# First block of a cross-attention kernel: token scores in 32 columns by head pairs, tile 0 scored among the last heads, norms by channel halves, constant products in idle waits

## The chip, the cores and the metric

The kernel runs on one core of one Trainium2 chip. The metric is the device time of one execution in microseconds. Its engines are TensorE (PE, with its weight loads PEld), VectorE (DVE), ScalarE (ACT), GpSimd (POOL) and SyncE (SP), which issues the transfers.

## What is computed

Eight sequences of 56 tokens (448 tokens, 256 channels) pass two cross-attention layers over a context of 1500 tokens, then an MLP, then a third attention over the same context (the "audio" attention). The part that the change touches, cut from the reference:

```python
def _layer_norm(x, scale, offset):
    mu = jnp.mean(x, axis=-1, keepdims=True)
    var = jnp.var(x, axis=-1, keepdims=True)
    return (x - mu) * jax.lax.rsqrt(var + LN_EPS) * scale + offset
def _cross_attention(q_in, kv_in, wq, bq, wk, bk, wv, bv, wo, bo, bias_k, bias_v):   # H 16 heads, K 128
    qh = (q_in @ wq + bq).reshape(b, q_len, H, K)
    kh = (kv_in @ wk + bk).reshape(b, t, H, K)
    kh = jnp.concatenate([kh, jnp.broadcast_to(bias_k, (b, 1, H, K))], axis=1)
    ...
    weights = jax.nn.softmax(logits, axis=-1)
    return ctx @ wo + bo
x = res + _cross_attention(_layer_norm(x, ...), xf_1, ...)
x = res + _cross_attention(_layer_norm(x, ...), xf_2, ...)
h = _layer_norm(x, ln_mlp_scale, ln_mlp_offset)
x = x + jax.nn.gelu(h @ w_fc1 + b_fc1, approximate=False) @ w_fc2 + b_fc2
```

The appended key `bias_k` is one more context position. The kernel calls it the token, and its logit the token score.

## The kernel before

Every float32 operand of a large product is split into a high and a low float16 part, made by ACT (high) and DVE (low), and each product is three matmuls (high by high, high by low, low by high: `mm3`, `PASSES`). All order is written out by hand: each engine has its own instruction list, and semaphores join them. Each engine takes its own list strictly as written.

**Layer norm** (`layer_norm(n)`). PE sums the channels with a constant matrix `dmean` (1/256), DVE subtracts the mean (`xc`), ACT squares both channel halves (`sq`), DVE adds the halves, PE sums them (`var`), ACT takes the root, DVE the reciprocal, PE spreads it over the partitions (`rs`), DVE scales (`xn`), ACT and DVE write the high and the low part of `hT`, half by half.

**Query projection** (`query_projection(l)`, 16 heads). On PE a head is `query(h)` (six matmuls from `hT` into a bank TB), a token score (three matmuls with 16 columns of `bkm` into bank M) and the product through the keys, `through_keys(h)` (six matmuls, one bank for each channel half). PE runs `query(h + 2)` ahead of `through_keys(h)`. ACT and DVE follow with three things for each head, in this order on both: the head's query (`hring`, ACT L1112, semaphore `q_hi`; DVE L1337, `q_lo`), a piece of a later weight (`weights_high` L1103, `weights_low` L1332; heads 0 to 11 only), and the two halves of the **previous** head's key product (ACT L1121, DVE L1351, `qp_lo`). So the query of head h stands on ACT behind the key product of head h - 2.

**Attention** (`attention(l)`). The rows (head, query) of a batch are 7 tiles of 128, 56 tiles in a layer. `scores(x)` is 18 matmuls into three banks and one matmul that adds the token score (`tokrow`, brought by two transfers from `tok_hl`); DVE takes the maxima, ACT the exponentials, the result is split, transposed by transfers, and `weigh(x - 2)` is 36 matmuls. Scores and weighing take turns on PE.

**POOL** splits the context (`split`) and once for each layer spreads the token's value over the heads (`spread_values`, L704), in layer 0 behind batch 0, in layer 1 behind batch 1.

**MLP** (`mlp`). Among the third norm and the MLP stand `unit`s, pieces of the audio keys and values (six matmuls each). Behind the norm ACT loads the Gelu table, and ACT and DVE make unit 6, 7, 8 and four weight pieces ahead of the first hidden chunk.

In a trace's rows `SC` is the memory of the six banks S, TB and M, `prob` also holds `hring`, and `core` holds weights, `hT`, context and probabilities. L730 is the helper that issues nearly every matmul.

Of the kernel before, what the change touches and what calls it, by code (L numbers as in the profile page):

```python
# [17 lines left out]
ALU = mybir.AluOpType  # L18
# [8 lines left out]
P = 128  # L27
DC = D // P
# [62 lines left out]
def build(nc, x_t, ctx_nat, ctx_t, ctx_p, mask, pack, vrows, gate, wq, wk, wv, wo, wkv2, wq2, wo2, w1, w2, scratch, out):  # L91
    es = ExitStack()
    with es:
# [24 lines left out]
        bkm = core[:, at:at + 2 * 2 * H * H // 2].bitcast(F16).rearrange("p (l i h g) -> p l i h g", l=2, i=2, h=H)  # L118
# [52 lines left out]
        tok_hl = small[0:H, 0:NQ].bitcast(F16).rearrange("p (s n) -> p s n", s=2)  # L171
# [51 lines left out]
        QB = [S[0], S[1], PV[0], PV[1]]  # L223
        rs = S[0][:, 8:8 + NQ]


        in_x = sem("in_x")
        in_gate = sem("in_gate")
# [104 lines left out]
        sq_part = sem("sq_part")  # L333
# [47 lines left out]
        LN_UNITS = [[0, 1], [2, 3], [4, 5], [6, 7, 8]]  # L381
# [54 lines left out]

        def width(c):

            return LAST if c == NT - 1 else P
# [5 lines left out]
        def _(sp):  # L445
# [31 lines left out]
            def token_row(l, b):  # L477

                g = B * l + b
                if g > 1:  # L480
                    sp.wait_ge(score_ready, 3 * RT * (g - 1))
                sp.wait_ge(tok_ready, l + 1)
                for i in range(2):
                    sp.dma_start(tokrow[i:i + 1, b % 2, :].rearrange("p (h q) -> p h q", h=H),
                                 tok_hl[:, i, b * Q:(b + 1) * Q]).then_inc(tokrow_full[b % 2], 16)
# [128 lines left out]
        def _(pool):  # L614
# [7 lines left out]

            nc.gpsimd.memset(one[:, :], 1.0)
# [3 lines left out]
            nc.gpsimd.memset(dmean[:, :], 1.0 / D)  # L627
# [10 lines left out]
            for l in range(2):  # L638
                for i in range(2):
                    src = bkd16[:, l, i, :].unsqueeze(2).broadcast_to([P, H, H])  # L640
                    ins = nc.gpsimd.affine_select(out=bkm[:, l, i, :, :], in_=src, compare_op=ALU.is_equal, fill=0.0,
# [57 lines left out]
            def spread_values(l):  # L699

                pool.wait_ge(bvd_ready, 1)
                if l > 0:
                    pool.wait_ge(ah_mm, H * l)
                nc.gpsimd.tensor_tensor(bvm[:, :, :], bvd16[:, l, :].unsqueeze(1).broadcast_to([P, H, P]),  # L704
                                        onehot[:, :].unsqueeze(2).broadcast_to([P, H, P]), ALU.mult).then_inc(bvm_ready, 1)

            for g in range(2 * B):
                split(g, False)
                split(g, True)
                if g == 0:  # L710
                    spread_values(0)
                if g == B + 1:
                    spread_values(1)
# [14 lines left out]
        def _(pe):  # L728
# [3 lines left out]
            def layer_norm(n, x_count, fill=lambda at: None):  # L732
                if n == 0:
                    pe.wait_ge(const_ready, 1)
                    pe.wait_ge(in_x, 16)
                else:
                    pe.wait_ge(x_ready, x_count)
                for c in range(DC):
                    ins = mm(S[2][:, 0:NQ], dmean[:, :], xT[:, c, :], c == 0, c == DC - 1)
                ins.then_inc(mean_ready, 1)  # L740
                fill(0)
                pe.wait_ge(sq_ready, n + 1)

                for j in range(NQ // QP):
                    ins = mm(S[0][0:QP, j:j + 1], sq[:, 0, j * QP:(j + 1) * QP], dmean[:, 0:1], True, True)
                ins.then_inc(var_ready, 1)
                fill(1)

                pe.wait_ge(rs_ready, n + 1)
# [4 lines left out]
                fill(2)  # L754

# [11 lines left out]

            def query_projection(l):
                def query(h):
                    if l > 0 or h >= 2:  # L770
                        pe.wait_ge(q_lo, H * l + h - 1)
                    j = h % HPC
                    for c in range(DC):
                        w = weights_in(W_Q[l] + h // HPC * 2, c).rearrange("p s (c n) -> p s c n", c=DC)
                        if h == 0:
                            pe.wait_ge(h_ready, DC * l + c + 1)
# [4 lines left out]
                def through_keys(h):  # L781
                    w = weights_in(W_Q[l] + h // HPC * 2 + 1).rearrange("p s (j n) -> p s j n", j=HPC)
                    pe.wait_ge(q_lo, H * l + h + 1)
                    q = lambda i: hring[:, h % 4, i, :]
                    if l == 0 and h == 0:
                        pe.wait_ge(const_ready, 4)
                    ins = mm3(M[0:H, 0:NQ], lambda i: bkm[:, l, i, h, :], q, h == 0, h == H - 1)
                    if h == H - 1:
                        ins.then_inc(tok_scores, 1)
                    for c in range(DC):  # L790
# [3 lines left out]
                        ins = mm3(QB[n % 4][:, 0:NQ], lambda i: w[:, i, h % HPC, c * P:(c + 1) * P], q, True, True)  # L794
# [954 lines left out]
```

## Time and profile before

| what | value |
|---|---|
| time, median of 3 runs (range) | 1497.91 us (1496.62 to 1499.87) |
| the profiled execution | 1499.85 us, of which the span of instructions is 1497.90 us |
| busy | PE 95%, DVE 68%, ACT 56%, POOL 35% |
| mean granted TensorE clock | 0.992 |

The busy shares are averages over stages. The stages are, in order: norm and query projection of layer 0 (to 75.6 us), attention 0 (to 509 us), output projection (to 557 us), norm and query projection of layer 1 (to 620 us), attention 1, output projection (to 1104 us), norm and MLP (to 1158 us), audio attention (to the end).

### The profile page before, as it was taken

The numbers are of one execution on the slowest core, as the hardware profiler recorded it, in microseconds if no ns is written. First come the engines' busy times: TensorE is split into PE (matmuls) and PEld (weight loads), VectorE is DVE, ScalarE is ACT, GpSimd is POOL, SyncE is SP. The second block draws the span as 40 slices with busy tenths as digits, with TensorE's granted clock in tenths as the row PEclk, the third lists the DMA queues.
The fourth block names the chain that finished last, engine by engine and source line by source line (L and its number), as shares of the span: only waits on it lengthen the run. The fifth ranks groups of instructions, "written<-read, shape, count | busy, mean of one in ns | idle before, by whom it ended". The sixth has DMA issues, their size and how long they took to land.

```text
span 1497.9 us, 24514 instructions
## 1 busy us (share of the span) xinstructions
PE 1420.7 (95%) x9106; PEld 878.5 (59%) x9106; DVE 1023.4 (68%) x2094; ACT 831.4 (56%) x1437; POOL 517.9 (35%) x459
## 2 busy tenths in 40 slices
PE   7899999999999998999999999999988899999986
PEld 3356666666666643466666666666544455555554
DVE  5855555555555656676666566665655999999996
ACT  4555444555445545545544555444544677777773
POOL 4623334335235100053433433530011555555500
PEclk9999999999999999999999999999999999999999
DMA  5189899889898730299988989988622799999997
GB/s 206 53 176 201 175 181 184 166 179 186 165 176 182 141 129 29 52 216 194 182 174 179 186 163 175 194 163 152 183 50 43 139 221 215 208 210 223 212 188 143
DMA packets 670770, 246.88 MB, mean 165 GB/s; under 512 B 643404, under 2 KB 644924, under 8 KB 670652
## 3 DMA queue, kind: packets, MB, share of 16 engines
q1 hardware_dynamic: 670652, 245.32, 80.4%
q8 instruction: 73, 1.20, 0.3%
q14 instruction: 45, 0.37, 0.1%
HBM read 85.28 MB, written 0.52 MB: 57 GB/s over the span
## 4 chain that ended last, share of the span: by engine, by line
PE 75%; DVE 16%; ACT 4%; issue 3%; DMA 2%; SPq 1%; ACTq 0%; DVEq 0%
PE SC L730 41%; PE PV L730 34%; DVE qc L1443 4%; DVE prob L1425 3%; DVE core L1484 3%; DVE core L1476 1%; DVE core L1332 1%; ACT prob L1135 1%; ACT core L1144 1%; DMA core<-qc 1%; DVE mx L1418 1%; DMA core<-in_wv_dram 0%; ACT core L1186 0%; DMA core<-core 0%; DVE std L1492 0%
## 5 line engine op out<-in xcount | busy, mean ns | idle before, releaser
L730 PE MATMUL PV<-core 128*128 128x256 f16 (+1 forms) x4800 | 541.6, 271 | 7.8 <-issue 3.5
L730 PEld LDWEIGHTS PV<-core 128*128 128x128 f16 x4800 | 461.3, 98 | 75.8 <-issue 6.8
L1135 ACT ACTIVATE prob<-SC,core 128x500 f32<-128x500 f32 x336 | 223.9, 675 | 420.5 <-DVE core L1449 420.5
L730 PE MATMUL SC<-ctxT,qc 128*128 128x500 f16 x2016 | 443.1, 374 | 2.6 <-DVE qc L1351 2.6
L1418 DVE TENSOR_REDUCE mx<-SC 128x1 f32<-128x500 f32 x336 | 224.7, 669 | 297.1 <-PE SC L730 297.1
L730 PEld LDWEIGHTS SC<-ctxT,qc 128*128 128x128 f16 x2016 | 196.0, 97 | 209.9 <-DVE qc L1351 3.5
L663 POOL CAST ctxT<-stage 128x750 f16<-128x750 f32 x64 | 68.5, 1070 | 461.9 <-PE SC L730 247.4
L1476 DVE SCALAR_TENSOR_TENSOR core<-prob,core 128x1500 f16<-128x1500 f32 x112 | 196.4, 1753 | 23.7 <-ACT core L1144 23.7
L1144 ACT ACTIVATE core<-prob 128x1500 f16<-128x1500 f32 x112 | 162.7, 1453 | 3.5
L730 PE MATMUL SC<-ctxT 128*128 128x512 f16 x576 | 137.2, 382 | 11.2 <-DVE core L1484 11.1
L730 PE MATMUL SC<-qc 128*128 128x512 f16 x480 | 113.3, 380 | 19.7 <-DVE mx L1425 19.6
L663 POOL CAST core<-stage 128x768 f16<-128x768 f32 x64 | 67.4, 1054 | 143.1 <-DMA stage<-in_ctx_nat_dram 138.5
L1193 ACT ACTIVATE prob<-prob,mx 128x1500 f32<-128x1500 f32 x56 | 86.6, 1546 | 50.9 <-DVE mx L1425 50.7
L683 POOL CAST ctxT<-stage 128x768 f16<-128x768 f32 x32 | 27.9, 871 | 243.7 <-PE SC L730 147.8
L1443 DVE SCALAR_TENSOR_TENSOR qc<-prob,rsc,qc 128x1500 f16<-128x1500 f32 x56 | 108.3, 1933 | 1.6 <-ACT qc L1202 1.6
L665 POOL TENSOR_TENSOR core<-stage,core 128x768 f16<-128x768 f32 x64 | 105.2, 1644 | 5.1
L665 POOL TENSOR_TENSOR ctxT<-stage,ctxT 128x750 f16<-128x750 f32 x64 | 102.3, 1598 | 5.1
L730 PEld LDWEIGHTS SC<-ctxT 128*128 128x128 f16 x576 | 55.2, 98 | 80.4 <-DVE core L1484 18.6
L1202 ACT ACTIVATE qc<-prob,rsc 128x1500 f16<-128x1500 f32 x56 | 86.3, 1541 | 22.6 <-DVE rsc L1434 22.5
L1425 DVE CUSTOM_DVE_ANT_0 prob<-SC,rowbuf 128x1500 f32<-128x1500 f32 x56 | 95.8, 1711 | 1.9 <-PE SC L730 1.3
L1484 DVE SCALAR_TENSOR_TENSOR core<-SC,rstd,core 128x256 f16<-128x256 f32 x192 | 83.3, 476 | 19.8 <-ACT core L1186 19.8
L695 POOL TENSOR_SCALAR qc<-qc,hm 128x112 f16<-128x112 f16 x112 | 80.2, 736 | 31.9 <-DVE qc L1665 21.1
(140 smaller groups left out, 1303.6 us busy)
## 6 DMA issues: line engine op xcount, KB each, us to landing
stage<-in_ctx_nat_dram SPq DMA_DIRECT2D x64, 384.0 KB, 4.0
stage<-in_ctx_t_dram SPq DMA_DIRECT2D x64, 375.0 KB, 3.4
stage<-in_ctx_p_dram SPq DMA_DIRECT2D x32, 384.0 KB, 3.9
core<-in_wq_dram SPq DMA_DIRECT2D x8, 512.0 KB, 3.7
core<-in_wk_dram SPq DMA_DIRECT2D x8, 512.0 KB, 4.2
core<-in_wv_dram SPq DMA_DIRECT2D x8, 512.0 KB, 5.4
core<-in_wo_dram SPq DMA_DIRECT2D x8, 512.0 KB, 5.8
core<-core SPq DMA_TRANSPOSE x224, 3.9
```

Source lines behind the costliest of these rows:

```text
L663: nc.gpsimd.tensor_copy(hi, src).then_inc(split_hi, 1)
L665: nc.gpsimd.tensor_tensor(lo, src, hi, ALU.subtract).then_inc(stage_free, 1)
L730: return nc.tensor.matmul(o, a, c, start=start, stop=stop, skip_group_check=skip)
L1135: nc.scalar.activation(prob[:, i, c * CW:c * CW + w], SETS[i][c][:, 0:w], ACT.Exp, bias=nmax[:, i, :], accum_out=sum3[:, i, c:c + 1]).then ...
L1144: nc.scalar.activation(ph[:, i, 0:T], prob[:, i, 0:T], ACT.Copy, scale=UP).then_inc(ph_hi, 1)
L1193: nc.scalar.activation(prob[:, i, 0:T], prob[:, i, 0:T], ACT.Exp, scale=-1.0, bias=mx3[:, i, 0:1], accum_out=sum3[:, i, 0:1]).then_inc(as_ ...
L1202: nc.scalar.activation(aph[:, i, 0:T], prob[:, i, 0:T], ACT.Copy, scale=rsc[:, y % 4, 1:2]).then_inc(aph_hi, 1)
L1418: nc.vector.tensor_reduce(mx3[:, t % 2, c:c + 1], SETS[t % 2][c][:, 0:w], AX_X, ALU.max)\
L1425: nc.vector.tensor_tensor_reduce(out=prob[:, i, 0:T], in0=scores_of(y), in1=maskb[:, b % 2, :], scale=1.0, scalar=3.0e38, op0=ALU.add, op1 ...
L1443: nc.vector.scalar_tensor_tensor(aph[:, i, TC:TC + T], prob[:, i, 0:T], rsc[:, y % 4, 1:2], aph[:, i, 0:T], ALU.mult, ALU.subtract).then_i ...
L1476: nc.vector.scalar_tensor_tensor(ph[:, i, TC:TC + T], prob[:, i, 0:T], UP, ph[:, i, 0:T], ALU.mult, ALU.subtract).then_inc(ph_lo, 1)
L1484: ins = nc.vector.scalar_tensor_tensor(lo[:, i, :, :], src[:, i, :, :], rstd[:, n:n + 1], hi[:, i, :, :], ALU.mult, ALU.subtract)
```

## The change

- **Token scores.** High and low of `bkm` stand side by side as 32 columns, so a head's token score is two matmuls instead of three. They are issued for two heads at once, ahead of the even head's key product, when both heads' `hring` is there (`q_lo` of the odd head). The sum has four rows, so `token_row` issues four transfers instead of two.
- **Tile 0.** Its three chunks of scores go ahead of `through_keys(14)`, ahead of `through_keys(15)` and behind it; the token part of ACT and DVE goes ahead of head 14's key product. Tile 1's maxima go ahead of tile 0's low part on DVE.
- **Norms.** `xc`, squares and variance by halves; DVE copies and adds the two 112x4 sums instead of the 128x448 add. The first product (`first_product`, also for the MLP) starts with the high part. The output's halves are waited for one by one (`wo_half`, `f2_half`).
- **Constant products.** `keep_clock(n)` issues n products of `dmean` with itself: 10 at the start, 4, 2 and 5 in norm 0; 3, 5, 2 and 4 around norm 1.
- **Elsewhere.** `spread_values` is four pieces, behind batch 2 of each layer. Two of layer 0's four early weight pieces move into the norm's second fill, with the scaling of the biases. In the MLP unit 8 goes behind hidden chunk 1, the table load behind unit 7, and the four weight pieces go one to each of chunks 0 to 3.

```diff
             def spread_values(l):
...
-                nc.gpsimd.tensor_tensor(bvm[:, :, :], bvd16[:, l, :].unsqueeze(1).broadcast_to([P, H, P]),
-                                        onehot[:, :].unsqueeze(2).broadcast_to([P, H, P]), ALU.mult).then_inc(bvm_ready, 1)
+                for h in range(0, H, HPC):
+                    ins = nc.gpsimd.tensor_tensor(bvm[:, h:h + HPC, :], bvd16[:, l, :].unsqueeze(1).broadcast_to([P, HPC, P]),
+                                                  onehot[:, h:h + HPC].unsqueeze(2).broadcast_to([P, HPC, P]), ALU.mult)
+                ins.then_inc(bvm_ready, 1)
...
-                if g == 0:
-                    spread_values(0)
-                if g == B + 1:
-                    spread_values(1)
+                if g % B == 2:
+                    spread_values(g // B)
...
+            def keep_clock(count):
+
+                for _ in range(count):
+                    mm(TB[1][:, 0:P], dmean[:, :], dmean[:, :], True, True)
...
+            def first_product(o, n, chunk, width):
+
+                for c in range(DC):
+                    w = weights_in(chunk, c).rearrange("p s (c n) -> p s c n", c=DC)
+                    pe.wait_ge(h_hi, DC * n + c + 1)
+                    for i in range(2):
+                        mm(o, w[:, i, c, 0:width], hT[:, 0, c, :], c == 0 and i == 0, False)
+                for c in range(DC):
+                    w = weights_in(chunk, c).rearrange("p s (c n) -> p s c n", c=DC)
+                    pe.wait_ge(h_ready, DC * n + c + 1)
+                    ins = mm(o, w[:, 0, c, 0:width], hT[:, 1, c, :], False, c == DC - 1)
+                return ins
...
                 def through_keys(h):
                     w = weights_in(W_Q[l] + h // HPC * 2 + 1).rearrange("p s (j n) -> p s j n", j=HPC)
-                    pe.wait_ge(q_lo, H * l + h + 1)
                     q = lambda i: hring[:, h % 4, i, :]
-                    if l == 0 and h == 0:
-                        pe.wait_ge(const_ready, 4)
-                    ins = mm3(M[0:H, 0:NQ], lambda i: bkm[:, l, i, h, :], q, h == 0, h == H - 1)
-                    if h == H - 1:
-                        ins.then_inc(tok_scores, 1)
+                    if h % 2 == 0:
+                        pe.wait_ge(q_lo, H * l + h + 2)
+                        token_score(h)
+                        token_score(h + 1)
...
                 for h in range(H):
                     if h + 2 < H:
                         query(h + 2)
+                    if h >= H - 2:
+                        pe.wait_ge(qp_lo, DC * (H * l + H - 4) + h - (H - 2) + 1)
+                        scores(l, 0, h - (H - 2))
                     through_keys(h)
-
-            def scores(l, x):
+                scores(l, 0, NB - 1)
...
-            layer_norm(0, 0)
+            pe.wait_ge(mean_const, 1)
+            keep_clock(10)
+            layer_norm(0, lambda at: keep_clock((4, 2, 5)[at]))
             query_projection(0)
             attention(0)
             output_projection(0)
-            layer_norm(1, DC)
+            keep_clock(3)
+            layer_norm(1, lambda at: keep_clock((5, 2, 4)[at]))
...
             def ln_units(at):
-                if at == 2:
-                    table(ACT.Gelu)
                 for n in LN_UNITS[at + 1]:
                     unit_high(n, None)
-                if at == 2:
-                    for i in range(4, 8):
-                        weights_high(2 * W_M + i)
             layer_norm(2, ln_units)
+            table(ACT.Gelu)
             for f in range(FC):
...
+                if f == 1:
+                    unit_high(FIRST_MLP_UNIT, None)
...
+                if f < 4:
+                    weights_high(2 * W_M + 4 + f)
```

On PE, two heads in the middle of a query projection: `SC<-core` is a query, `16x448` or `32x448` a token score, and the rows of six from `prob,core` at 128x448 are key products. Before:

```order
L730 MATMUL SC<-core 128x448 x6
L730 MATMUL SC<-prob,core 16x448 x3
L730 MATMUL SC<-prob,core 128x448 x6
L730 MATMUL SC<-core 128x448 x6
L730 MATMUL SC<-prob,core 16x448 x3
L730 MATMUL PV<-prob,core 128x448 x6
```

And now:

```order
L742 MATMUL SC<-core 128x448 x6
L742 MATMUL SC<-prob,core 32x448 x4
L742 MATMUL SC<-prob,core 128x448 x6
L742 MATMUL SC<-core 128x448 x6
L742 MATMUL PV<-prob,core 128x448 x6
```

The second head's token score moved ahead of the first head's key product, with its wait for the second head's `q_lo`.

On PE at the end of a query projection, where `SC<-ctxT,qc` are scores and `one,rowbuf` the token part of a tile. Before:

```order
L730 MATMUL SC<-prob,core 16x448 x3
L730 MATMUL SC<-prob,core 128x448 x6
L730 MATMUL SC<-prob,core 16x448 x3
L730 MATMUL PV<-prob,core 128x448 x6
L730 MATMUL SC<-ctxT,qc 128x500 x18
L730 MATMUL SC<-one,rowbuf 128x1
```

And now:

```order
L742 MATMUL SC<-ctxT,qc 128x500 x6
L742 MATMUL SC<-prob,core 32x448 x4
L742 MATMUL SC<-prob,core 128x448 x6
L742 MATMUL SC<-ctxT,qc 128x500 x6
L742 MATMUL PV<-prob,core 128x448 x6
L742 MATMUL SC<-ctxT,qc 128x500 x6
L742 MATMUL SC<-one,rowbuf 128x1
```

Two of tile 0's three chunks moved ahead of the last two heads' key products.

On ACT from the third norm's `hT` on, where `SC,rstd` are units, `core<-core` weight pieces and `prob<-SC,pk` the Gelu of a hidden chunk. Before:

```order
L1092 ACTIVATE core<-prob,pk 128x448 x2
L1075 ACT_TABLE_LOAD
L1075 ACTIVATE warm<-epsc 128x1
L1186 ACTIVATE core<-SC,rstd 128x2x4x64 x3
L1103 ACTIVATE core<-core 128x512 x4
L1286 ACTIVATE prob<-SC,pk 128x448 x2
```

And now:

```order
L1149 ACTIVATE core<-prob,pk 128x448 x2
L1245 ACTIVATE core<-SC,rstd 128x2x4x64 x2
L1133 ACT_TABLE_LOAD
L1133 ACTIVATE warm<-epsc 128x1
L1341 ACTIVATE prob<-SC,pk 128x448
L1160 ACTIVATE core<-core 128x512
L1341 ACTIVATE prob<-SC,pk 128x448
L1245 ACTIVATE core<-SC,rstd 128x2x4x64 x2
L1160 ACTIVATE core<-core 128x512
```

The first Gelu moved ahead of unit 8 and of the four weight pieces.

## Rows read from the trace of the kernel before

**Rows 1.** Stretches: us, busy of PE, PEld, DVE, ACT, POOL, then PEclk, DMA share, GB/s

```profile
105.67:501.00 395.33, 395.33 (x2804) 269.71 (x2803) 226.25 (x520) 199.78 (x410) 145.95 (x112) 1.00 0.90 179
501.00:558.60 57.60, 52.63 (x320) 30.54 (x318) 33.28 (x58) 27.81 (x50) 7.24 (x6) 1.00 0.53 133
558.60:567.90 9.30, 3.88 (x20) 2.53 (x21) 4.06 (x9) 2.63 (x5) 0.00 (x0) 0.87 0.00 0
1162.00:1498.00 336.00, 301.01 (x1753) 170.93 (x1751) 313.34 (x556) 243.63 (x272) 142.27 (x160) 0.98 1.03 196
...
53.40:54.50 1.10, 1.10 (x4) 0.43 (x5) 1.10 (x1) 0.00 (x0) 1.10 (x2) 0.52 0.00 0
```

**Rows 2.** Timeline, layer 1's heads: start, us, engine, line, operation, [idle before]

```profile
596.93 1.30 PE L730 MATMUL SC<-core 128*128 128x448 f16 x6
...
600.26 1.31 PE L730 MATMUL SC<-core 128*128 128x448 f16 x6
...
609.39 1.30 PE L730 MATMUL SC<-core 128*128 128x448 f16 x6
610.62 1.98 PE L730 MATMUL SC<-prob,core 128*16 128x448 f16 x9
612.43 1.30 PE L730 MATMUL SC<-core 128*128 128x448 f16 x6
...
610.03 0.63 ACT L1112 ACTIVATE prob<-SC,pk 128x448 f16<-128x448 f32 x1
...
610.71 0.68 DVE L1337 SCALAR_TENSOR_TENSOR prob<-SC,pk,prob 128x448 f16<-128x448 f32 x1
```

**Rows 3.** Timeline, layer 0's heads, and a wait in its output projection

```profile
40.84 1.37 DVE L1332 SCALAR_TENSOR_TENSOR core<-core 128x512 f16<-128x512 f32 x1
...
47.54 3.61 POOL L704 TENSOR_TENSOR core<-core,onehot 128x2048 f16<-128x2048 f16 x1
...
53.40 2.42 PE L730 MATMUL SC<-core 128*128 128x448 f16 x6 [3.04 <-DVE prob L1337]
...
58.09 1.30 PE L730 MATMUL SC<-core 128*128 128x448 f16 x6
...
511.39 3.56 PE L730 MATMUL SC<-qc,core 128*128 128x448 f16 x18 [2.01 <-DVE core L1332]
```

**Rows 4.** DVE's weight pieces, the line L1332: ns min/median/max, first and last start

```profile
L1332 DVE SCALAR_TENSOR_TENSOR core<-core x72: 626/682/3608, 10.2 to 1128.9; 128x512 f16<-128x512 f32 x72
```

**Rows 5.** Timeline of PE, first tiles of attention 1 and attention 0

```profile
620.88 3.97 PE L730 MATMUL SC<-ctxT,qc 128*128 128x500 f16 x18 [1.30 <-DVE qc L1351]
625.19 0.18 PE L730 MATMUL SC<-one,rowbuf 128*128 128x1 f16 x1 [0.34 <-DMA rowbuf<-small]
...
658.59 1.58 PE L730 MATMUL PV<-core 128*128 128x256 f16 x13 [0.90 <-DVE core L1366]
...
97.76 4.11 PE L730 MATMUL PV<-core 128*128 128x256 f16 x36 [1.02 <-DMA core<-core]
```

**Rows 6.** Timeline of PE, norms 0 and 1 and the first heads

```profile
4.51 3.33 PE L730 MATMUL SC<-xT,dmean 128*128 128x448 f32 x4 [4.51 <-DMA xT<-in_x_t_dram]
...
19.03 4.80 PE L730 MATMUL SC<-core 128*128 128x448 f16 x15 [0.57 <-DVE core L1324]
...
558.66 1.77 PE L730 MATMUL SC<-xT,dmean 128*128 128x448 f32 x4 [1.25 <-DVE xT L1589]
...
567.90 5.70 PE L730 MATMUL SC<-core 128*128 128x448 f16 x18 [2.29 <-DVE core L1324]
```

**Rows 7.** Timeline of PE, from the third norm into the MLP

```profile
1123.18 1.47 PE L730 MATMUL SC<-ctxT 128*128 128x512 f16 x6 [3.10 <-DVE core L1484]
...
1128.12 1.30 PE L730 MATMUL SC<-core 128*128 128x448 f16 x6 [1.20 <-ACT prob L1286]
1131.45 1.84 PE L730 MATMUL PV<-prob,core 128*128 128x448 f16 x6 [2.04 <-DVE prob L1644]
1133.10 2.63 PE L730 MATMUL SC<-ctxT 128*128 128x512 f16 x6
```

More of the change, by code:

```diff
@@ L332, in build @@
         rs_row = sem("rs_row")
-        sq_part = sem("sq_part")
         q_hi = sem("q_hi")
@@ L482, in token_row @@
                 sp.wait_ge(tok_ready, l + 1)
[L483 to L485 removed]
+                for n in range(4):
+                    part, i = divmod(n, 2)
+                    sp.dma_start(tokrow[n:n + 1, b % 2, :].rearrange("p (h q) -> p h q", h=H),
+                                 tok_hl[part * H:(part + 1) * H, i, b * Q:(b + 1) * Q]).then_inc(tokrow_full[b % 2], 16)
             def mask_load(b):
@@ L741, in layer_norm @@
                 fill(0)
[L742 to L746, printed above, removed]
+                if n == 2:
+                    pe.wait_ge(ob_ready, 1)
+                for c in range(DC):
+                    pe.wait_ge(sq_ready, DC * n + c + 1)
+                    for j in range(NQ // QP):
+                        ins = mm(VAR[c][0:QP, j:j + 1], sq[:, c, j * QP:(j + 1) * QP], dmean[:, 0:1], True, True)
+                    ins.then_inc(var_ready, 1)
                 fill(1)
+                if n == 0:
+                    pe.wait_ge(const_ready, 1)
                 pe.wait_ge(rs_ready, n + 1)
@@ L812, in scores @@
                     pe.wait_ge(stage_free, 8 * g + 4)
-                for c in range(NB):
+                for c in range(NB) if only is None else (only,):
                     if x == 1 and c == 2:
@@ L852, in attention @@
             def attention(l):
-                for x in range(TILES + LAG):
+                for x in range(1, TILES + LAG):
                     if x < TILES:
@@ L1034, in mlp @@
                 hidden(1)
+                unit(FIRST_MLP_UNIT, None)
                 for f in range(FC):
@@ L1258, in _ @@
             act.wait_ge(in_pack, 32)
-            layer_norm(0, lambda at: [weights_high(2 * W_Q[0] + i) for i in range(4) if at == 0])
+            layer_norm(0, lambda at: [weights_high(2 * W_Q[0] + i) for i in ((0, 1), (2, 3), ())[at]])
             act.wait_ge(bq_scaled, 1)
@@ L1629, in ln_units @@
                     unit_low(n, None)
-                if at == 2:
-                    for i in range(4, 8):
-                        weights_low(2 * W_M + i)
             layer_norm(2, ln_units)
-            for c in range(DC):
-                ins = nc.vector.tensor_scalar(xT[:, c, :], xT[:, c, :], col("b_fc2", c), None, ALU.add)
-            ins.then_inc(x_biased, 1)
             for f in range(FC):
```

143 lines of the change are left out of this document (99 added, 44 removed).

## The prediction, made before the changed kernel had run

> **What bounds the kernel now.** I read the busy time by stretches first. In the attention of layer 0 PE is busy for all of 395.33 us [rows 1], and layer 1 is the same from 662 us on. There a microsecond that an earlier stage saves or loses moves everything behind it unchanged. The audio attention is DVE's (313.34 of 336.00 us busy [rows 1]) and untouched, so it too only shifts. What the change can win or lose lies in the short stages between: two norms with query projections, the first tiles of both attentions, the third norm with the MLP. I read these in the timeline, PE first, then ACT and DVE where PE waits.
>
> In a query projection PE is the bound, but the engines behind it are not far off. Around head 14 of layer 1 PE starts query 14 at 609.39, which is the end of head 11's key product, and has finished it at 610.62. ACT comes to query 13, long finished, only at 610.03, since the key product of head 11 stands ahead of it in ACT's list. DVE writes its low part from 610.71 to 611.39 [rows 2]. Today nobody needs it so early.
>
> In layer 0 two things come on top. POOL's spread stands from 47.54 to 51.15; PE then waits 3.04 us, and the clock is at half rate (0.52 [rows 1]) for the matmuls behind it: six take 2.42 us [rows 3]. The weight piece that DVE began in that time is the longest of its line, 3.61 us [rows 4]. And while POOL splits context, a weight piece takes 1.37 us on DVE [rows 3], where the line's median is 0.68 [rows 4].
>
> The first tiles have four waits (1.30, 0.34, 0.90 and 1.02 us [rows 5]). In the norms PE does little (3.88 us busy in 9.30, clock 0.87 [rows 1]) and comes back at half clock: 18 matmuls take 5.70 us, against 1.30 for six at full clock [rows 6, 2]. Into the MLP PE waits 3.10, 1.20 and 2.04 us, and then has slow matmuls [rows 7].
>
> **The change part by part** (minus is time saved).
>
> *Token scores by pairs.* Saved: two matmuls of 448 columns for each pair, 0.21 us each by the spacing of a query's six (1.23 us from 609.39 to 610.62), and one restart behind a wait, about 0.1. Eight pairs: -4.2 us in a layer. Added: the even head's token score now waits for the odd head's query. For pair 12 and 13 PE would be ready at 610.62, and that low part ends at 611.39, so with 0.05 us for the signal PE waits 0.8 us [rows 2]. It is a loop and not a single loss: the key product that is held up is the one that ACT waits for next. Pairs 2, 6, 10 and 12 pay that 0.8, as does 14, where a chunk of tile 0 stands in the place of a query: 4.1 us. Pairs 4 and 8 pay more, since a weight piece on ACT and DVE has to wait for the key product of head 3 or 7 and stands ahead: query 10 begins at 596.93, is done after 1.23 us, and the low part of query 9 releases PE at 600.26 (today that holds query 11) [rows 2]; 2.1 us each, 4.2 us. Pair 0 has no key product ahead and pays nothing. Sum of waits 8.3; of today's waits two of 0.3 us go (596.93 and a head of 3.04 us, 609.39 to 612.43, make 599.97, and PE starts at 600.26). Net +3.5 us in each layer. In layer 0 pairs 6, 8 and 10 meet POOL's splitting: 0.6 us more on DVE each, +1.8. The bounds of this term: no new wait at all (-4.8 a layer) if the odd query came earlier than these rows show, and 2.1 for every pair (+10) if weights always stood ahead. I take the rows' own values.
>
> *Spread moved.* The 3.04 us wait and the slow head behind it go: from 53.40 to the next query at 58.09 are 4.69 us for one head of 3.04, so -(3.04 + 1.65) = -4.7 in layer 0. In layer 1 the spread is what stood behind the 0.90 us wait of PE at 658.59 [rows 5]: -0.9. Where it goes, behind batch 2 and in four pieces of about 0.9 us, its cover is an attention in which PE waits for nothing [rows 1]. Without that cover each piece would cost up to 0.9.
>
> *Tile 0 among the heads.* The wait for the last key product (1.30) goes, since a chunk (a third of 3.97 us) covers it, and so does that for the token row (0.34) [rows 5]. Four transfers instead of two begin some 1.2 us later in their list, but the token part is done two heads earlier, and I leave 0.2 for it: -1.4 in each layer. Tile 1's maxima ahead of tile 0's low part bring tile 1's probabilities forward: the 1.02 us at 97.76 [rows 5] goes, -1.0 in layer 0.
>
> *Norm 0.* Ten constant products: by columns (128 of 448) of the mean's two, 3.33 us at half clock [rows 6], ten are 4.8 us. Begun at about 1 us, behind POOL's first fill, they end at about 5.9, past x (4.51), so the mean starts 1.4 late and runs in 1.77, as at 558.66, instead of 3.33: even. DVE's list (weight pieces, biases) sets the rest as before. The gain is the clock behind it: 15 of the first 18 matmuls at 0.32 us (4.80 in all [rows 6]) instead of 0.21, -1.7. If the clock is not up by then, nothing.
>
> *Norm 1.* The constant products lie in waits such as the 1.25 and 2.29 us [rows 6] and keep the clock: the 18 matmuls take 4.1 (three queries of 1.23 and 0.4 for the third's wait) instead of 5.7, -1.6. The high part is there about 0.5 before the low part at 567.90 (less than DVE's 0.68 for one such pass), the output's first half is added 0.6 earlier (half of six matmuls), and the variance by halves takes eight matmuls instead of four but no large add, -0.1. Sum -2.8. If PE is slow all the same, -1.2 of it is left.
>
> *Third norm and MLP.* The first Gelu stands behind four weight pieces and unit 8 now, and ahead of them afterwards. Walking the lists with the durations of these rows, each of PE's matmuls finds its Gelu, unit and weight ready: -(3.10 + 1.20 + 2.04), and the slow six matmuls (1.84 for 1.30) and slow unit (2.63 for 1.47 [rows 7]), -1.7. For the second half of the variance I put back 0.7; the x halves give 0.3 at the end. Sum -7.6. At the least -4.5, if ACT, which gets a weight piece more in each of four chunks beside the mask row, falls 1 us behind in three of them.
>
> *The sum.* Layer 0: +3.5 + 1.8 - 4.7 - 1.4 - 1.0 - 1.7 = -3.5. Layer 1: +3.5 - 1.4 - 0.9 - 2.8 = -1.6. MLP -7.6. Together -12.7. The profiled execution's own time is 1499.85 (its span 1497.90), which gives 1487.2; the runs' median is 1497.91, 1.9 lower, and so the prediction is 1485.2.
>
> *A rule against it.* A gap of 2.01 us at 511.39 left the granted clock at 1.00 [rows 1, 3], and the 3.04 us gap at 53.40 had it at 0.52; the new waits of 2.1 to 2.8 us lie between. The Trainium skill, in "TensorE: Matmul & The Clock Gate" under "HAM oscillation — how this bites in real kernels", says that pauses between bursts of matmuls send the gate back to half rate, each time anew. By the first row the waits cost themselves alone, as in the sum above. By the rule those of pairs 4 and 8 would each bring a slow head too, which is the second rival below.
>
> **The rivals.**
>
> 1. *No wait for the pair.* Then the 8.3 and 1.8 us of waits are not paid: 8.3 x 2 + 1.8 = 18.4 less, 1467. For it: PE is the bound today. Against it: ACT's order is unchanged, and 611.39 stands in the trace. Chance 0.10.
> 2. *The clock falls in the long waits.* Four waits (pairs 4 and 8 of both layers), each with a slow head of 1.65 us extra as at 53.40: +6.6, 1492. For it that row, against it 511.39. Chance 0.20.
> 3. *The MLP gives only part*, ACT or DVE becoming the bound there: +3.1, 1488. For it: ACT has a mask row in the same chunks. Chance 0.14.
> 4. *Slower: the clock stays low through the heads.* At 0.40 us a matmul (2.42 for six) 14 are 5.6 us a head instead of 3.04; half of each pair's wait hides in it, so 2 us a head. From 7 of the 32 heads on the whole gain is eaten; with all, 1549. Against it: between the waits PE works for 5 us on end. Chance 0.05.
>
> The forecast itself has 0.51, with a range of its own of 1482 to 1488.
>
> **How the numbers follow.** 1485.2 is the forecast's. The range of 8 in 10 takes in rivals 2 and 3 and part of the way to the first: 1477 to 1492. No change, for a measurement of this kernel, is within 0.2% (3 us). Faster is all but rival 4 and the far end of rival 2: 0.92; same 0.04; slower 0.04.
>
> **What the profile after would show.** Right: in both query projections PE waits for DVE's query part at every second head, 0.8 us, and 2 us or more at heads 4 and 8; the granted clock at 1.00 from the first query of layer 1; no wait of PE longer than 0.5 us from the third norm to the end of the MLP; two scores chunks ahead of the last key products, and attention 1 starting about 1.6 us sooner behind the last head. Wrong: no waits at every second head (rival 1), a granted clock near 0.5 behind the long ones (2, 4), Gelus late (3), or waits of PE in either attention where the spread now stands.

## The result and the profile after

The changed kernel takes 1494.53 us (median of 20 runs, 1490.38 to 1501.23), the kernel before 1500.15 beside it (20 runs). The ratio is 0.9967, 95% interval 0.9957 to 0.9978: faster, by 5.0 us (3.3 to 6.5), where 12.7 were forecast; 1485.2 and its range 1477 to 1492 missed. The forecast was added to 1497.91, the median of three runs; the 20 runs of the kernel before give 1500.15, so 2.2 us of the distance come from the starting value. The profiled execution has a span of 1497.1 us (time 1498.82), only 0.8 less than the profile before. The executions spread over 11 us, so two single profiles can differ by several us for reasons other than an edit.

Stretches that answer to [rows 1], same columns:

```profile
107.28:503.00 395.72, 395.72 (x2806) 269.79 (x2807) 226.53 (x520) 199.17 (x408) 153.17 (x117) 1.00 0.90 179
503.00:561.30 58.30, 54.55 (x325) 31.64 (x324) 32.77 (x57) 27.82 (x50) 7.25 (x6) 0.97 0.50 131
561.30:567.00 5.70, 5.25 (x37) 4.13 (x37) 1.91 (x6) 1.41 (x3) 0.00 (x0) 1.00 0.01 3
...
57.10:59.50 2.40, 2.40 (x9) 1.03 (x8) 1.90 (x4) 1.59 (x3) 1.97 (x2) 0.56 0.00 0
```

Attention 0 is as full as before, so what the early stages lose does move everything. Norm 1's clock is at 1.00, against 0.87. The two stretches do not end at the same step: from the mean to the first query norm 1 takes 8.30 us (561.36 to 569.66) instead of 9.24. The last row is a head in layer 0 behind a long wait of PE: the clock is near half there.

The timeline of PE in both query projections (answers to [rows 2, 3]; L742 is the matmul helper of the changed kernel):

```profile
39.74 2.16 PE L742 MATMUL SC<-prob,core 128*32 128x448 f16 x10 [2.12 <-DVE prob L1399]
...
46.41 2.16 PE L742 MATMUL SC<-prob,core 128*32 128x448 f16 x10 [1.11 <-DVE prob L1399]
...
54.47 2.83 PE L742 MATMUL SC<-prob,core 128*32 128x448 f16 x10 [2.50 <-DVE prob L1399]
57.09 2.36 PE L742 MATMUL SC<-core 128*128 128x448 f16 x6
...
588.53 2.16 PE L742 MATMUL SC<-prob,core 128*32 128x448 f16 x10 [2.12 <-DVE prob L1399]
594.94 2.16 PE L742 MATMUL SC<-prob,core 128*32 128x448 f16 x10 [0.84 <-DVE prob L1399]
```

The pairs' waits came as forecast, 0.84 and 2.12 where 0.8 and 2.1 stood (0.71 for the last pair, where 0.8 stood). In layer 1 they add up to 8.31 (forecast 8.3). The wait at 54.47 brought six matmuls in 2.36 instead of 1.30.

The MLP, timeline of PE (answers to [rows 7]), with no wait in it:

```profile
1128.78 2.56 PE L742 MATMUL SC<-core 128*128 128x448 f16 x12
1131.17 1.46 PE L742 MATMUL SC<-ctxT 128*128 128x512 f16 x6
...
1133.61 1.30 PE L742 MATMUL PV<-prob,core 128*128 128x448 f16 x6
```

The waits of 3.10, 1.20 and 2.04 are gone; the longest one left before the audio query is 0.38.

The first tiles (answers to [rows 5]): the timeline of DVE, ACT, SP and PE.

```profile
79.97 1.19 DVE L1417 SCALAR_TENSOR_TENSOR qc<-PV,qc 128x448 f16<-128x448 f32 x2 [1.21 <-ACT qc L1182]
81.08 1.84 DVE L1483 TENSOR_REDUCE mx<-SC 128x1 f32<-128x500 f32 x3
...
83.14 0.68 ACT L1194 ACTIVATE prob<-SC,core 128x500 f32<-128x500 f32 x1 [1.12 <-DVE core L1514]
...
86.74 1.57 SPq L510 DMA_TRANSPOSE core<-core  x1
...
90.74 4.10 PE L742 MATMUL PV<-core 128*128 128x256 f16 x36 [1.73 <-DMA core<-core]
98.80 1.38 PE L742 MATMUL PV<-core 128*128 128x256 f16 x11 [0.17 <-DMA core<-core]
...
107.28 4.11 PE L742 MATMUL PV<-core 128*128 128x256 f16 x36 [0.56 <-DMA core<-core]
...
637.10 4.09 PE L742 MATMUL PV<-core 128*128 128x256 f16 x36 [1.60 <-POOL ctxT L677]
...
646.78 3.45 PE L742 MATMUL PV<-core 128*128 128x256 f16 x30 [1.78 <-DMA core<-core]
```

PE has scored tile 0 at 81.2, but its three maxima stand in one row behind the last key product's low parts. The exponential begins at 83.14, 1.94 us behind the tile's last score (before: 81.10, 1.12 behind it), and PE waits 1.73 us for tile 0's probabilities where it waited 1.03. The 1.02 us at 97.76 ahead of tile 1's weighing did shrink, to 0.17, but 0.56 us now stand ahead of tile 2's. In layer 1 two waits of 1.60 and 1.78 stand where 0.79 and 0.08 stood.

Norm 0 (answers to [rows 6]), DVE, POOL and PE:

```profile
12.38 3.17 DVE L1394 SCALAR_TENSOR_TENSOR core<-core 128x512 f16<-128x512 f32 x2 [0.34 <-ACT core L1160]
15.47 1.00 DVE L1689 TENSOR_SCALAR pk<-pk 128x16 f32<-128x16 f32 x4
16.39 1.26 DVE L1382 SCALAR_TENSOR_TENSOR prob<-prob,pk,SC 128x448 f32<-128x448 f32 x2
...
12.19 0.81 POOL L675 CAST ctxT<-stage 128x750 f16<-128x750 f32 x1 [0.95 <-DMA stage<-in_ctx_t_dram]
...
12.18 2.02 PE L742 MATMUL SC<-ident,std 112*128 112x112 f32 x8 [1.07 <-DVE std L1378]
...
17.91 2.02 PE L742 MATMUL SC<-core 128*128 128x448 f16 x5 [1.54 <-ACT core L1149]
21.17 4.54 PE L742 MATMUL SC<-core 128*128 128x448 f16 x13 [1.24 <-DVE core L1386]
25.64 2.17 PE L742 MATMUL SC<-prob,core 128*32 128x448 f16 x10
```

PE has spread the norm's factor at 14.20, but DVE works on two weight pieces (3.17 us, since POOL's first split began at 12.19) and the biases until 16.39. The clock is at half again from the row matmuls at 12.18, and the first token score comes at 25.64 (before: 23.76).

### The profile page after: what moved, and what is told of

It reads as the page before. It is cut to its first block, busy times and chain, and to the rows that moved or that the text cites. A ratio compares the mean times of both kernels' runs of the same rounds, so it can differ in the third digit from the quotient of the medians.

```text
span 1497.1 us, 24693 instructions
## 1 busy us (share of the span) xinstructions
PE 1424.3 (95%) x9168; PEld 893.0 (60%) x9168; DVE 1023.2 (68%) x2097; ACT 831.6 (56%) x1437; POOL 520.7 (35%) x465
## 4 chain that ended last, share of the span: by engine, by line
PE 74%; DVE 16%; ACT 3%; issue 3%; DMA 3%; SPq 2%; ACTq 0%; DVEq 0%
PE SC L742 41%; PE PV L742 33%; DVE qc L1508 3%; DVE prob L1490 3%; DVE core L1549 2%; DVE qc L1417 2%; DMA core<-core 1%; DVE core L1394 1%; DVE prob L1399 1%; DVE core L1541 1%; DMA core<-qc 1%; DMA core<-in_wv_dram 1%; SPq L512 1%; ACT prob L1194 0%; ACT qc L1182 0%
## 5 line engine op out<-in xcount | busy, mean ns | idle before, releaser
L742 PE MATMUL PV<-core 128*128 128x256 f16 (+1 forms) x4800 | 540.5, 271 | 9.7 <-DMA core<-core 4.2
L742 PEld LDWEIGHTS PV<-core 128*128 128x128 f16 x4800 | 460.9, 98 | 76.9 <-issue 6.3
L742 PE MATMUL SC<-ctxT,qc 128*128 128x500 f16 x2016 | 443.7, 374 | 0.0
L742 PEld LDWEIGHTS SC<-ctxT,qc 128*128 128x128 f16 x2016 | 195.9, 97 | 206.8
L742 PE MATMUL SC<-ctxT 128*128 128x512 f16 x576 | 138.6, 384 | 8.8 <-DVE core L1549 8.7
L742 PE MATMUL SC<-qc 128*128 128x512 f16 x480 | 113.9, 382 | 18.0 <-DVE mx L1490 18.0
L675 POOL CAST core<-stage 128x768 f16<-128x768 f32 x64 | 57.0, 891 | 163.7 <-DMA stage<-in_ctx_nat_dram 163.7
L677 POOL TENSOR_TENSOR core<-stage,core 128x768 f16<-128x768 f32 x64 | 109.8, 1716 | 5.1
L742 PEld LDWEIGHTS SC<-ctxT 128*128 128x128 f16 x576 | 55.6, 99 | 78.2 <-DVE core L1549 15.2
L742 PEld LDWEIGHTS SC<-qc 128*128 128x128 f16 x480 | 45.2, 98 | 77.0 <-issue 29.3
```

The source lines that it names most:

```text
L675: nc.gpsimd.tensor_copy(hi, src).then_inc(split_hi, 1)
L677: nc.gpsimd.tensor_tensor(lo, src, hi, ALU.subtract).then_inc(stage_free, 1)
L742: return nc.tensor.matmul(o, a, c, start=start, stop=stop, skip_group_check=skip)
```

## The experiments

Theory A: the gain was lost in the lists of DVE and SP. Theory B: it was lost to PE's clock, which falls behind waits at places that differ between executions. Each ratio is to the kernel before, run beside it. The changed kernel's own ratio is 0.9967 in its 20 runs and 0.9973 in the 11 runs beside e1 to e4; where a difference to it is given "by the ratios", it is taken from these.

**e1_again.** No edit.

> The changed kernel once more, for a second profile and a time beside the next three. Theory A (lists): what was lost against the forecast stands in DVE's and SP's lists, so it comes back in every execution: M's first matmul near 25.6, the first tile's probabilities turned near 86.7, weigh(0) of layer 0 near 90.7. Theory B (clock): it is lost where the clock falls behind waits, at places that differ from one execution to the next: the slow stretches of the first profile (head behind 57.1, six rows from 513.16, third norm from 1109) need not come back. With A the time is 5 to 6 us below the kernel before, with B the two profiles differ from each other by 3 us or more in span.

1495.56 us, ratio 0.9973 (0.9957 to 0.9989). Its profile (span 1493.0) differs from the first one most at the start and in the heads. Norm 0, DVE, POOL and PE, and a head of layer 1:

```profile
11.59 1.29 DVE L1394 SCALAR_TENSOR_TENSOR core<-core 128x512 f16<-128x512 f32 x2 [0.34 <-ACT core L1160]
...
12.81 0.82 POOL L675 CAST ctxT<-stage 128x750 f16<-128x750 f32 x1 [2.36 <-DMA stage<-in_ctx_t_dram]
...
20.56 2.17 PE L742 MATMUL SC<-prob,core 128*32 128x448 f16 x10
...
583.81 3.46 PE L742 MATMUL SC<-prob,core 128*32 128x448 f16 x10 [2.12 <-DVE prob L1399]
```

Here the two pieces end as POOL's split begins: 1.29 us instead of 3.17, and M begins 5.1 us sooner. The same wait of 2.12 that cost nothing more at 588.53 now brings a slow row (3.46 for 2.16; the clock is 0.59 from 583.8 to 587.1). Neither theory alone fits. In norm 0 the lists allow an early and a late start of M, and a few tenths of a us decide between them; in the heads the wait is the same in both profiles and the clock differs.

**e2_norm0.** DVE's list of norm 0 (the biases, then the two pieces, both behind the norm):

```diff
-                for i in ((0, 1), (2, 3), ())[at]:
-                    weights_low(2 * W_Q[0] + i)
-                if at == 1:
+                if at == 2:
...
+                for i in ((0, 1), (), (2, 3))[at]:
+                    weights_low(2 * W_Q[0] + i)
```

> Norm 0 with DVE's two weight pieces of head 0's keys and the bias scaling behind the norm instead of in its second wait. Theory A: those (3.17 and 1.00 us in DVE's list from 12.38 to 16.39) hold up the norm's multiply, which could begin at about 14.2; M's first matmul at 22.6 to 23.2 instead of 25.64, and the whole 2.5 to 3 us less than the changed kernel. Theory B: PE is at half clock there anyway and is the bound; 0 to 1 us less.

1497.26 us, ratio 0.9984 (0.9969 to 0.9999): no gain. The norm's multiply moved from 16.39 to 13.46 as expected. But the biases (2.33 us) and pieces (2.69) now met POOL's splits in front of query 0's low part, for which PE waits 3.88 us (M begins at 24.73):

```profile
22.62 2.18 PE L742 MATMUL SC<-core 128*128 128x448 f16 x6 [3.88 <-DVE prob L1399]
```

**e3_max0.** Tile 0's first two maxima in the query projection:

```diff
+                    if h == H:
+                        maximum(TILES * l, 0)
+                        maximum(TILES * l, 1)
                     if h > 0:
...
-                    if x < TILES:
+                    if 0 < x < TILES:
...
-                    if x < TILES and x != 1:
+                    if 1 < x < TILES:
```

> Tile 0's first two row maxima stand ahead of the last key product's low parts in DVE's list. Theory A: tile 0's first exponential (83.14) is held up by three maxima in a row from 81.08; with one left it begins at about 82.2, SP's transposes, which stand one behind the other from then on, move with it, and each layer's attention settles about 0.9 us sooner: 1.8 us less than the changed kernel. Rival: the transposes wait for something else (DMA engines full of context), 0 to 0.4 us.

1492.11 us, ratio 0.9951 (0.9935 to 0.9967): 2 to 3 us below the changed kernel by the ratios, with intervals that overlap. The step itself is clear: ACT's first exponential begins 1.12 us behind tile 0's last score (78.34 to 79.46) instead of 1.94, and PE's wait is halved:

```profile
87.05 4.09 PE L742 MATMUL PV<-core 128*128 128x256 f16 x36 [0.86 <-DMA core<-core]
```

In layer 1 the first wait falls from 1.57 to 0.58, but the second one stays and grows.

**e4_own.** Each head's token score waits for its own query:

```diff
-                    if h % 2 == 0:
+                    if h < H - 2:
+                        pe.wait_ge(q_lo, H * l + h + 1)
+                        token_score(h)
+                    elif h == H - 2:
                         pe.wait_ge(q_lo, H * l + h + 2)
```

> Token scores in 32 columns as in the change, but each head's two matmuls wait only for its own query and stand ahead of its own key product (the last pair stays together). Theory of the forecast: the pair's waits, 8.25 us in layer 0 and 7.6 us in layer 1 for pairs 2 to 12, are the price of pairing; they go, two of 0.3 us come back in each layer, and the time is 14 us less than the changed kernel (15 to 16 if the slow head behind 57 goes too). Rival 1: ACT's list is the bound of the heads, and new waits of PE take their place: 0 to 7 us less. Rival 2: the stages behind cannot use it (POOL's splitting of the context, SP's list): the heads are 14 us shorter and the total only 7 to 10.

1480.15 us, ratio 0.9875 (0.9853 to 0.9897): by the ratios 14 to 15 us less than the changed kernel, as the forecast's price for the pairs' waits says (14, or 15 to 16 with the slow head). PE's waits in the heads of layer 1, all of them:

```profile
563.43 1.31 PE L742 MATMUL SC<-core 128*128 128x448 f16 x6 [0.31 <-DVE prob L1402]
578.20 1.31 PE L742 MATMUL SC<-core 128*128 128x448 f16 x6 [0.31 <-DVE prob L1402]
590.12 1.31 PE L742 MATMUL SC<-core 128*128 128x448 f16 x6 [0.31 <-DVE prob L1402]
606.56 2.16 PE L742 MATMUL SC<-prob,core 128*32 128x448 f16 x10 [0.71 <-DVE prob L1402]
```

ACT's order in the heads feeds PE without the pairs' waits, so rival 1 of this run falls, and no stage behind gave the time back.

**e5_before.** The kernel before, a second profile.

> The kernel before once more, for a second profile. Theory B (clock): the places at which PE's clock falls differ from one execution to the next, so the 2.01 us gap ahead of the output projection of layer 0 may bring the slow six rows (5.25 us instead of 3.56) here too, and the starting point of M moves by more than 1 us from 23.76. Theory A: the same places as in the first profile, to 0.3 us.

Span 1500.7. M begins at 23.93 (23.76), but the output projection of layer 0 is slow:

```profile
511.08 5.25 PE L730 MATMUL SC<-qc,core 128*128 128x448 f16 x18 [2.01 <-DVE core L1332]
```

M's start is as theory A expected, the slow rows are as theory B did. The clock is 0.57 from 511 to 515. The runs e6 and e7, untouched in this stage, have 5.25 too, so the 3.56 of [rows 3] was the exception of four. All 14 profiles have this gap of 2.01 us: eight of them show 5.25 behind it, six 3.56 or 3.57.

**e6_mlp.** The kernel before with the MLP's edits of the change alone, on PE, ACT and DVE; the core of them:

```diff
-        LN_UNITS = [[0, 1], [2, 3], [4, 5], [6, 7, 8]]
+        LN_UNITS = [[0, 1], [2, 3], [4, 5], [6, 7]]
...
+                if f == 1:
+                    unit_high(FIRST_MLP_UNIT, None)
...
+                if f < 4:
+                    weights_high(2 * W_M + 4 + f)
```

> The kernel before with the MLP's part of the change alone (unit 8 behind the second hidden tile, the table behind the units, the second weights spread over the first four hidden tiles, the bias at the third); norms as before. The forecast's walk: the waits of 3.10, 1.20 and 2.04 us and 1.7 us of slow matmuls go, 8.0 us less than before. Rival: ACT falls behind with a piece more in four hidden tiles, 4.5 us less. If the step gave nothing by itself, 0.

1494.06 us, ratio 0.9949 (0.9926 to 0.9972): by the ratio 7.6 us less, near the walk's 8.0. From the third norm's mean to the end the profile has 380.44 us, against 389.23 in the profile before.

**e7_spread.** The kernel before with the spread alone in four pieces and moved:

```diff
-                nc.gpsimd.tensor_tensor(bvm[:, :, :], bvd16[:, l, :].unsqueeze(1).broadcast_to([P, H, P]),
...
+                for h in range(0, H, HPC):
...
-                if g == 0:
-                    spread_values(0)
-                if g == B + 1:
-                    spread_values(1)
+                if g % B == 2:
+                    spread_values(g // B)
```

> The kernel before with POOL's spread alone moved behind the second batch and cut in four. The forecast's walk: the 3.04 us wait in layer 0 and the slow head behind it (1.65) go, and 0.9 us in layer 1: 5.6 us less than before. Rival: the wait only moves, since the splits that stood behind the spread now run while DVE works: 2 us less or no change.

1497.30 us, ratio 0.9976 (0.9962 to 0.9991), by the ratio 3.6 us less, between the forecast's 5.6 and the rival's 2; its interval takes in both. PE in layer 0, where 3.04 stood, and in layer 1:

```profile
50.49 1.31 PE L730 MATMUL SC<-core 128*128 128x448 f16 x6 [0.22 <-DVE prob L1337]
...
649.34 4.09 PE L730 MATMUL PV<-core 128*128 128x256 f16 x36 [1.05 <-DVE core L1366]
```

Layer 0's heads take 51.76 us instead of 56.22: -4.5, forecast -4.7, so the wait did not only move, as the rival had it. In layer 1 the wait of [rows 5] at 658.59 is still there, a tile sooner, with the spread gone (its pieces begin at 703.49). In e5, with the spread in place, it stands a tile sooner too (0.84 us at 653.35). So it was not the spread's, and the -0.9 had no ground.

**e8_best.** e3 and e4 together.

> The change with token scores waiting for their own head alone and tile 0's first two maxima ahead of the last low parts, together. If both act apart, as theory A has it: 15.4 and 1.8 to 3.4 us less than the changed kernel, about 1477. If the first tiles' wait is set by something else once the heads are shorter (POOL's splitting, context pieces in the DMA engines): no better than the first alone, 1480.

1479.68 us, ratio 0.9862 (0.9837 to 0.9888): as e4 alone within the intervals. In its profile the first token score comes at 27.18, late in the manner of the first profile, and in layer 1 PE waits for tile 1's transposes:

```profile
632.96 4.11 PE L742 MATMUL PV<-core 128*128 128x256 f16 x36 [2.55 <-DMA core<-core]
```

That second wait (1.23 in e4) took back what the maxima gave at the first one (0.59 instead of 1.60).

**e9_norm.** The changed kernel with DVE's list of norm 0 in another order (the biases in the first wait, the fourth piece behind the norm):

```diff
-                for i in ((0, 1), (2, 3), ())[at]:
-                    weights_low(2 * W_Q[0] + i)
-                if at == 1:
+                if at == 0:
...
+                for i in ((0, 1), (2,), (3,))[at]:
+                    weights_low(2 * W_Q[0] + i)
```

> The changed kernel with the bias scaling in the norm's first wait (DVE idle 1.16 us there) and the fourth weight piece behind the norm, so that one piece is left in the second wait. Theory A2: M's first matmul lies at 20.6 to 21.1 where DVE's two pieces end before POOL's first split begins, and at 24.5 to 27.2 where they overlap (3.2 us instead of 1.3); with one piece and no bias in that wait it lies at 20 to 22 in every execution, the median is 2 to 3 us less than the changed kernel's and the spread of the times smaller. Rival: whatever stands beside POOL's first split becomes longer, and the starting point stays between 23 and 27: no gain.

1493.51 us, ratio 0.9948 (0.9931 to 0.9965): 2.8 us below the changed kernel's 0.9967, as forecast, with intervals that overlap. DVE, POOL and PE:

```profile
12.85 0.69 DVE L1394 SCALAR_TENSOR_TENSOR core<-core 128x512 f16<-128x512 f32 x1 [0.34 <-ACT core L1160]
...
13.02 1.18 POOL L675 CAST ctxT<-stage 128x750 f16<-128x750 f32 x1 [3.23 <-DMA stage<-in_ctx_t_dram]
...
12.65 1.11 PE L742 MATMUL SC<-ident,std 112*128 112x112 f32 x8 [1.07 <-DVE std L1378]
...
21.36 2.16 PE L742 MATMUL SC<-prob,core 128*32 128x448 f16 x10
```

M begins at 21.36, in the two later runs with this edit at 21.83 and 21.47. In these three profiles the scatter of 20.6 to 27.2 is gone, and the six runs lie within 1491.19 to 1496.09.

**e10_noclock.** The changed kernel without constant products:

```diff
-            keep_clock(10)
-            layer_norm(0, lambda at: keep_clock((4, 2, 5)[at]))
+            layer_norm(0, lambda at: None)
...
-            keep_clock(3)
-            layer_norm(1, lambda at: keep_clock((5, 2, 4)[at]))
+            layer_norm(1, lambda at: None)
```

> The changed kernel without any constant product. The forecast: they are worth 1.7 us in norm 0 and 1.6 in norm 1, so 3.3 us more than the changed kernel, with 18 matmuls of the first queries of layer 1 in 5.7 us instead of about 4.1. Rival: in norm 0 the clock is down anyway when the queries begin, and the constant products only delay the mean; then norm 0 is 0 to 2 us shorter without them and only norm 1 loses its 1.6.

1496.09 us, ratio 0.9965 (0.9951 to 0.9978): not to be told from the changed kernel, where the forecast had 3.3 us more. Norm 1's 18 matmuls are slow again:

```profile
567.76 6.09 PE L742 MATMUL SC<-core 128*128 128x448 f16 x18 [1.57 <-ACT core L1147]
```

From the mean to the first token score norm 1 takes 14.51 us, against 12.6 in most profiles with the products (13.09 in the first): -1.9, forecast -1.6. Whether norm 0 gains or loses by them stays open: M began at 26.52, with DVE and POOL colliding as in the first profile, and the colliding profiles with the products have 24.50 to 27.18. In this profile none of the four long waits in the heads brought a slow row, which makes up for the loss in norm 1 there; whether that has to do with the missing products, one profile does not show.

**e11_all.** e8, e9, and on SP the loads of tile 1 one turn later:

```diff
-                    if x < TILES:
-                        loads(B * l + b, s)
+                    for y in {1: (), 2: (1, 2)}.get(x, (x,)):
+                        if y < TILES:
+                            b, s = divmod(y, RT)
+                            loads(B * l + b, s)
...
```

> Own waits for the token scores, tile 0's maxima ahead of the last low parts, the norm's list as in the run two before, and the context pieces of tile 1 on SP behind tile 1's transposes. Theory A: PE's wait for tile 1's transposes in layer 1 (1.73 to 2.55 us) comes from the context pieces and the weights that SP has put into the DMA engines just ahead of them, and goes; with the norm's 2 to 3 us the time is 4 to 5 us less than the version with the first two edits alone, 1475. Rival: the transposes of tile 2 are late in their place, and 2 us less remain, 1477.5.

1472.13 us (4 runs, 1471.28 to 1475.12), ratio 0.9809 (0.9790 to 0.9829): the fastest version, 28.6 us below the kernel before. By the ratios it is 8 us below e8, where 4 to 5 were forecast; the two intervals allow either. In the profile the first tiles of layer 1 are 2.6 us shorter than in e8's, and M begins 5.4 us sooner, in part because e8's profile had a late start. SP and PE in layer 1's first tiles:

```profile
615.76 1.38 SPq L510 DMA_TRANSPOSE core<-core  x1
617.68 1.44 SPq L512 DMA_TRANSPOSE core<-core  x1
619.16 1.36 SPq L486 DMA_DIRECT2D stage<-in_ctx_nat_dram  x2
...
615.75 4.09 PE L744 MATMUL PV<-core 128*128 128x256 f16 x36 [0.71 <-issue]
...
623.51 4.10 PE L744 MATMUL PV<-core 128*128 128x256 f16 x36
```

Tile 1's transposes stand ahead of the context pieces, and PE finds them ready. In the changed kernel they stood behind (SP, the first profile):

```profile
636.56 1.38 SPq L486 DMA_DIRECT2D stage<-in_ctx_nat_dram  x2
637.99 0.43 SPq L462 DMA_DIRECT2D core<-in_wo_dram  x1
638.52 1.83 SPq L510 DMA_TRANSPOSE core<-core  x1
```

**e12_longer.** e11 with more constant products in norm 0:

```diff
-            layer_norm(0, lambda at: keep_clock((4, 2, 5)[at]))
+            layer_norm(0, lambda at: keep_clock((6, 6, 7)[at]))
```

> The version before with 6, 6 and 7 constant products in norm 0's waits instead of 4, 2 and 5. If the clock falls because of the waits of about 1.1 us that are left there, the row matmuls take 1.0 us instead of 2.0 and the first 18 query matmuls 4.2 instead of 5: 1 to 2 us less. If it falls whatever fills the waits, the longer row delays the queries: 0 to 2 us more.

1477.24 us (4 runs), ratio 0.9839 (0.9819 to 0.9859), slower than e11. The clock held: the row matmuls take 1.11 us and not 2.02, the first 18 query matmuls 4.28 and not 4.89. One profile does not show that the longer fill did it, as e9 has 1.11 with the shorter one. M begins at 21.47, against 21.83, since DVE is the bound there by then. Of the profile's 6.3 us over e11's, 2.9 are slow matmuls ahead of the third norm's mean and the rest is spread; why the median is 5 us higher stays open.

## Why the prediction was wrong, step by step

The stages, from M's first matmul to the next marks, in us. "Pair" is the profile after less the profile before. "Mean" takes every profile above in which the stage has the one form or the other (3 or 4 before, 5 to 10 after). The means add up to -6.5, the measured difference is 3.3 to 6.5 less: with so few profiles a stage is known to a us or so.

| stage | forecast | pair | mean |
|---|---|---|---|
| to M's first matmul (norm 0) | -1.7 | +1.9 | -0.1 |
| heads of layer 0 | -0.8 | -0.7 | +1.0 |
| first tiles, layer 0 | -1.0 | +0.6 | +0.2 |
| output projection 0 and norm 1 | -2.8 | -0.9 | -4.5 |
| heads of layer 1 | +2.1 | +1.5 | +2.6 |
| first tiles, layer 1 | -0.9 | +1.3 | +0.8 |
| attention 1, output projection 1 | 0 | +1.4 | +0.6 |
| third norm to the end | -7.6 | -5.9 | -7.1 |
| sum | -12.7 | -0.8 | -6.5 |

Against the forecast the means lack 1.6 us in norm 0, 2.3 in the two heads' stages and 2.9 in the first tiles; the output projection and norm 1 gave 1.7 more.

- **Token scores by pairs, +3.5 a layer:** in layer 1 each wait was right to 0.1 us, and e4 shows their price by taking them away. Beside POOL's splitting two pairs paid 0.3 to 0.4 more in the first profile (1.11 and 2.50) where I had 0.6 at three. What failed is "the waits cost themselves alone", for which one row (511.39 at clock 1.00) was taken as typical. In six profiles with paired heads 12 of the 24 long waits were followed by a slow row (2.8 to 3.7 us for 2.16), some 1.65 us each with the row behind it: 3.3 us per execution, half of the second rival's 6.6. What decides it stays open. The length is not all: of the nine waits above 2.3 us seven did it, of the fifteen of 2.12 us five. The Trainium skill, "TensorE: Matmul & The Clock Gate", section "HAM oscillation — how this bites in real kernels", has PE slow down again behind pauses between bursts; the pauses of its example, waits for transfers, are longer than these. Here gaps of 2.1 to 2.8 us did it half of the time.
- **Spread moved:** -4.7 in layer 0 was right (e7: -4.5). The -0.9 in layer 1 failed: the row names DVE's line of the averages, and I gave the wait to a POOL instruction that ran beside it.
- **Tile 0 among the heads and tile 1's maxima, -1.4, -1.0:** PE's waits of 1.30 and 0.34 went. The step that failed is the one behind: I followed PE's scores and not what else is in the list of DVE, where tile 0's maxima came to stand behind the last low parts (e3). The 1.02 us ahead of tile 1 in layer 0 shrank in all profiles but one (e10: 0.98). In layer 1 tile 1's transposes met the context pieces that SP issues between the tiles (e11).
- **Norm 0, -1.7:** "DVE's list sets the rest as before" failed. The new list puts two pieces and the biases ahead of the multiply, and whether POOL's first split begins a few tenths of a us sooner or later than the second piece decides over 20.6 or 27.2. The clock was not up for the first 18 matmuls either: in the first profile it is at 0.50 from the row matmuls at 12.18 on, behind a wait of 1.07 us. The same wait (1.07 or 1.08) stands in eight profiles; four have the row matmuls at 2.02 us, three at 1.41 to 1.71, and e9 at 1.11, so the wait alone does not decide it. The Trainium skill, "SBUF — State Buffer", section "SBUF: two separate sides", describes a port pair that DVE, with two inputs in SBUF, and GpSimd lock in turn for a whole instruction. The two pieces of 1.29 us, 3.17 beside a split, agree with it.
- **Norm 1, -2.8:** the clock was held and 1.6 measured as 1.9 (e10). The rest of -4.5 is the baseline: the profile before had an output projection and a norm of 64.46 us, three others of the same code 67.74 to 67.78. That the stage gained more than forecast is luck of the starting profile.
- **Third norm and MLP, -7.6:** right, -7.1 and alone 7.6 (e6).
- **The range:** it took in the second rival, but not that the first tiles and norm 0 would give nothing at all. In the means they stand 4.5 us above the forecast.

## What to carry to other kernels

When a step is moved on one engine, walk the lists of all engines to the end of what it feeds: tile 0's scores came early, its maxima did not, and the transposes after them met other transfers. Before a matmul waits for two heads instead of one, price the wait against what pairing saves: in layer 1 the paired heads of e1, without their 8.31 us of waits and 1.6 of a slow row, take 44.9 of 54.8 us, the single ones of e4, without 1.3 of waits, 46.3 of 47.7. So 8.3 us of waits instead of 1.3, and the slow row, were paid to save 1.4. With terms of one or two us, take a second profile of the kernel before; stages of the same code differed by 3 us.

## What the runs showed of the hardware that was not expected

- The same 2.01 us gap ahead of the output projection left the clock at 1.00 in one profile of the kernel before and brought 0.57 in another, and over all 14 profiles 18 matmuls behind it took 5.25 us in eight and 3.56 in six. The same 2.12 us gap in the heads did both within one execution (e1); in layer 1 the wait of pair 4 was followed by a slow row in four of the six profiles with paired heads, the equal wait of pair 8 in none.
- A full stretch can slow down without a wait: in the first profile after, PE works on end from 1108 to 1117 and the clock falls from 1.00 to 0.50; 12 matmuls take 5.30 us instead of 2.76. The same rows take 5.30 in e10 and e12, and 2.76 in the profile before, e2, e3 and e11.
- Transposes issued directly behind two context pieces and a weight chunk landed late: the six transposes between 618 and 650 us took 5.8 us at the median from issue to landing in e1. In the kernel before they took 3.9, with the first one of tile 1 issued 2.5 us behind such pieces.
